# A gated attention and mixture-of-experts kernel on one core: zero products ahead of the first projections, later clears, deviation and local weights moved on VectorE

## The chip, the cores and the metric

One core of one Trainium2 chip runs the kernel in one launch. The time is that of the device in microseconds, the median of three runs. The profile is one more execution, recorded by the hardware profiler. Engines are named as in the profile: PE is TensorE (matrix products; PEld are its weight loads), DVE is VectorE, ACT is ScalarE, POOL is GpSimd, SP is SyncE, which issues the DMAs.

## The reference, cut to what matters

```python
x  = hidden                                   # (2, 1024, 128) fp32
xn = layernorm(x)
s  = xn + global_latent_attn(rmsnorm(xn, n1)) # 16 query heads, 4 key/value heads of 8, causal
s  = s  + local_gqa_attn(rmsnorm(s, n2))      # the same heads, window of 32 keys
y  = moe(xn)                                  # router: top 4 of 8 experts, softmax over the chosen four
                                              # expert: gate and up (2 x 256), clipped, SwiGLU, down
out = x + s * silu(y)
```

Each attention projects q, k and v, turns q and k (rope), brings each head's q and k to root-mean-square 1, and takes softmax(q k / sqrt(8)) v, then an output projection. The global attention's k and v come from a latent: k = (x kv_down) k_up, and the kernel folds kv_down and k_up (and v_up) into one 128 x 64 weight at its start.

## The kernel before

**Stages.** There are two batches of 1024 tokens; each is projected in two halves of 4 tiles of 128 tokens. `qh` counts halves: 0 and 1 are batch 0 for the global attention, 2 and 3 batch 1, 4 to 7 the same for the local one. A half passes through steps with names: `stats` (mean and variance, and the deviation's argument: for layernorm and rmsnorm at once), `std` (inverse square root by Newton steps), `norm` (x normalised), `xT` (four transposes on TensorE and one copy from PSUM to SBUF), `project0` and `project1` (two tiles each: the product with `wproj_g`, 200 columns of q, k, v and router logits, on TensorE, and the eviction to `qk` and `v` on VectorE, lines 1151 and 1153), `low` (`xl`, line 1212: what the fp16 copy `xh` of xT leaves out), `swap`, `squares`, `sum`, `newton1`, `newton2`, `rotate` (rope and the head norms, VectorE), `split`, `copies` (fp16 high and low parts of q and k into `stk`), `turn` (DMA transposes of `stk` into `qkT`, issued by SP).

**Prologue.** SP issues all loads in one order: x of the first half, constants and global weights, x of the second half, then 2 MB of gate and up weights in four loads, biases, 1 MB of down weights, local weights, x of batch 1. TensorE waits for the first eight small loads, transposes `kv_down` and the router weight (lines 557, 558), then transposes x of half 0, multiplies `kvdT` with `kvu` (step `P`, line 562) and projects half 0 (line 631). VectorE in step `P` copies the two transposes out, scales the query weights (line 1064) and the key/value weight (line 1335). Then the expert weights: steps `W` n transpose four 128 x 128 blocks at a time (line 579), ScalarE copies them out as fp16 `guh` (line 872), step `V` subtracts that again with a product (line 587), and ScalarE writes the rest, `gul` (line 881); the last four groups are the down weights (line 876). They go through three banks of PSUM in turn, `RING` (banks 4, 5, 6). These steps are spread among the rotation steps of half 0.

**Attention.** A unit is one query tile against one key tile. Step `G` u issues the scores of unit u + 1 on TensorE (for a diagonal unit ahead of them eight products that hide later keys, line 663; then four score products, line 676) and the exponentials of unit u on ScalarE (two of 128 x 1024, line 916). Step `PV` issues the products with v (line 689) of unit u - 2; VectorE copies their sum out behind a query tile's last one (line 1273). `G` -1 issues only the scores of unit 0. Steps of the other halves stand between the units.

**Order.** `schedule()` writes one list of steps. Each engine walks it and issues what is its own, so the list is each engine's program order, and semaphores join the engines. In the prologue the order is written by hand: half 0 up to `turn` (with `xl` and the logits of half 0 in it), `std` and `norm` of half 1, the last weights step (biases, `gub`, and local weights `wproj_l` on VectorE), four steps `K` (TensorE alone: products of 512 columns that nobody reads, line 596, which keep it busy), `G` -1, and `xT` of half 1. The first `G` 0 follows. `project0` of half 1 stands behind `G` 0; its part on ScalarE is `xh` (line 901), between the exponentials of unit 0 and unit 1. TensorE's `xT` of half 1 waits for the norm and for `gub`.

**GpSimd.** It clears `kz` and `v` of batch 0 and the ends of `qkT` (lines 978 to 981), builds the matrices `far`, `later`, `sooner`, `hides`, `query` and `minus`, waits until half 0 is normed (`s_xn`), clears `kz` and `v` of batch 1 (lines 1007 to 1009) and builds the band mask (`wide` in `xsq`, and `outside`, lines 1013 to 1019).

**Names.** `link` makes an operation raise a semaphore that the same engine then waits for. `s_zero` counts the clears and masks; `s_pev` counts evicted projections (half 0: 1 and 2); `s_pw` products of the weights' preparation; `s_pe_` their evictions.

Of the kernel before, what the change touches and what calls it, by code (L numbers as in the profile page):

```python
# [51 lines left out]

KEPT_BUSY = 4
CLEARED, BANDED = 10, 9
# [25 lines left out]
def schedule():  # L80
# [17 lines left out]
    def Q(qh, first="stats", last="kz"):  # L98
        return [("Q", qh, k) for k in Q_STEPS[Q_STEPS.index(first):Q_STEPS.index(last) + 1]]
# [13 lines left out]
    steps += spread(Q(0, "swap", "sum") + Q(0, "newton1", "rotate"), weights[:-1])  # L113
    steps += Q(0, "split", "turn") + Q(1, "std", "norm") + weights[-1:] + [("K", n) for n in range(KEPT_BUSY)] + [("G", -1)] + Q(1, "xT", "xT")

# [55 lines left out]
    u = 4  # L171
# [49 lines left out]
def gated_attention_moe_kernel(nc, hidden, n1, n2, g_wq, g_kvd, g_ku, g_vu, g_wo, l_wq, l_wk, l_wv, l_wo,  # L221
# [8 lines left out]
    with ctx:  # L230
# [303 lines left out]
        def _(pe):  # L534
# [11 lines left out]
            def value_bank_evacuated():  # L546
# [6 lines left out]
                if results_out[0]:  # L553
                    pe.wait_ge(s_yd, results_out[0])

            pe.wait_ge(s_prep, 8 * 16)
            nc.tensor.transpose(SIDE[0:32, 0:128], kvd[:, :], ident).then_inc(s_pw, 1)
            nc.tensor.transpose(SIDE[:, 192:192 + E], rw_in[:, :], ident[0:E, 0:E]).then_inc(s_pw, 1)

            def first_weights():  # L560
                pe.wait_ge(s_pe_, 2)
                nc.tensor.matmul(SIDE[:, 128:192], kvdT[:, :], kvu[:, :], start=True, stop=True).then_inc(s_pw, 1)

            def weights(n):
# [17 lines left out]
            def low_weights(n):  # L582

                if n == 0:
# [3 lines left out]
                                 skip_group_check=True).then_inc(s_sub, 1)  # L588

            def keep_busy(n):  # L590

                if n == 0:
                    pe.wait_ge(s_th, 1)
                    pe.wait_ge(s_zero, 7)
                    pe.wait_ge(s_pev, 2)
                nc.tensor.matmul(PAIR[0][:, 0:512], far[:, :], guh[:, 0:4, :], start=True, stop=True)

# [247 lines left out]
            def y_back(g, k):  # L845
                if k == 1:
                    for i, at in result_parts(g):
# [10 lines left out]
            steps = {"P": first_weights, "Q": qkv, "R": router, "G": global_step, "PV": values_step, "S": local_scores, "L": local_step, "F": ffn, "Y": y_back,  # L858
                     "W": weights, "V": low_weights, "K": keep_busy}
            for kind, *args in SCHEDULE:  # L860
# [108 lines left out]
        def _(pool):  # L969
# [35 lines left out]

            pool.wait_ge(s_xn, 1)
            nc.gpsimd.memset(kz[:, 1, :, :].bitcast(fp32), 0.0).then_inc(s_zero, 1)
            link(nc.gpsimd.memset(v[:, 1, :, :, :], 0.0))
            nc.gpsimd.memset(v[:, 1, :, :, HD:HD + 1], 1.0).then_inc(s_zero, 1)

            def band_mask():
# [9 lines left out]

            def global_step(u):
                if u == BANDED:
                    band_mask()

            steps = {"G": global_step}
            for kind, *args in SCHEDULE:
                if kind in steps:
                    steps[kind](*args)


        @block.vector
        def _(dve):
# [34 lines left out]
            def weights(n):  # L1068
                if n == NW:
                    dve.wait_ge(s_pw, 4)  # L1070
                    bT = SIDE[:, 256:256 + 4 * E].rearrange("p (e m) -> p e m", m=4)
                    nc.vector.tensor_scalar(gub[:, :, 0:IT], bT[:, :, 0:IT], ALPHA, None, ALU.mult).then_inc(s_pe_, 1)
                    nc.vector.tensor_scalar(gub[:, :, IT:2 * IT], bT[:, :, IT:2 * IT], ACC, ACC, ALU.mult, ALU.add).then_inc(s_pe_, 1)
                    dve.wait_ge(s_att, 6 * 16)
                    projection_weights("l")
                    nc.vector.tensor_scalar(wproj["l"][:, H * HD:PROJ], wkv_in[:, :], norm_w["l"][:, 0:1], None, ALU.mult) \
                        .then_inc(s_pe_, 1)

# [14 lines left out]
            def qkv(qh, k):  # L1093
# [4 lines left out]
                if k == "stats" and ph == "g":  # L1098
                    dve.wait_ge(s_x[qh], 16)
                    for i, t in enumerate(ts):  # L1100
                        last = nc.vector.bn_stats(stats[:, i, :], xs[:, b, t, :])
                    link(last)
                    for i in range(HT):
                        last = nc.vector.bn_aggr(mv[:, i, :], stats[:, i, :])
                    link(last)
                    link(nc.vector.tensor_scalar(rs[:, qh % 2, 2, :], mv[:, :, 1], LN_EPS, ROOT, ALU.add, ALU.mult))

                    link(nc.vector.reciprocal(rs[:, qh % 2, 3, :], rs[:, qh % 2, 2, :]))
                    link(nc.vector.tensor_tensor(rs[:, qh % 2, 3, :], rs[:, qh % 2, 3, :], mv[:, :, 1], ALU.mult))
                    link(nc.vector.tensor_scalar(rs[:, qh % 2, 3, :], rs[:, qh % 2, 3, :], ROOT * ROOT, ROOT * RMS_EPS, ALU.mult, ALU.add))  # L1110
# [92 lines left out]
                if ph == "g":  # L1203
                    if k == "turn" and qh == 0:
# [3 lines left out]
                                                ALU.add).then_inc(s_lgs, 2)  # L1208
                    if k == ("turn" if qh == 0 else "low"):
                        dve.wait_ge(s_xh, qh + 1)  # L1210
# [117 lines left out]
            def first_weights():  # L1328
# [7 lines left out]

            steps = {"P": first_weights, "Q": qkv, "R": router, "G": global_step, "PV": values_step, "L": local_step, "F": ffn,
                     "W": weights, "O": result}
# [42 lines left out]
```

## Time and profile before

| | |
|---|---|
| median of 3 runs | 376.48 us (376.35 to 376.55) |
| the profiled execution: its time, its span | 376.39 us, 374.5 us |
| PE busy | 342.2 us (91%) |
| DVE busy | 297.8 us (80%) |
| ACT busy | 242.4 us (65%) |
| POOL busy | 11.4 us (3%) |
| chain of waits, by engine | PE 65%, ACT 14%, DVE 14%, issue 6%, DMA 1% |

Busy time is that of the hardware profiler; a busy engine need not be at its peak. Times of rows are counted from the span's start. In a timeline a row can be several instructions in a row of the same kind (x4): its length runs from the first one's start to the last one's end, and neighbours can overlap in it. `[0.42 <-DVE x]` says that the engine was idle for 0.42 us ahead of it and what it waited for. The chain of waits runs back from the last instruction to what released each.

### The profile page before, as it was taken

The page shows a single profiled execution, that of the slowest core. Times are in us where ns is not written, and L with a number is a line of the kernel's source. Part 1 is how long each engine was busy: PE and PEld are TensorE (multiplying, and loading weights), DVE is VectorE, ACT ScalarE, POOL GpSimd, SP SyncE. Part 2 cuts the span into 40 slices and gives each one's busy share as a digit, 9 for nine tenths or more (in the row PEclk, how much of TensorE's full clock was granted, in tenths as well). Part 3 has the DMA queues.
Part 4 walks back from the last instruction along what each step waited for, and adds up shares of the span by engine and source line. Part 5 has one row for each costly group of instructions (what it writes and reads, how often), then busy time and mean ns, then how long its engine had stood idle before and what let it go on. Part 6 is the DMA issues. An engine that isn't in the chain of part 4 may idle for free.

```text
span 374.5 us, 6138 instructions
## 1 busy us (share of the span) xinstructions
PE 342.2 (91%) x2181; PEld 156.7 (42%) x2181; DVE 297.8 (80%) x715; ACT 242.4 (65%) x306; POOL 11.4 (3%) x30
## 2 busy tenths in 40 slices
PE   1888899999999999989999899999999999999995
PEld 1653233223223333224455445555445554545552
DVE  5987986787774785886999997799995986859774
ACT  1589998999989999995272453624437263463631
POOL 8400000000000000000000000000000000000000
PEclk9999999999999999999999999999999999999999
DMA  5940170002011032088202251030133510301000
GB/s 146 312 119 6 41 256 3 0 19 54 0 38 35 2 52 37 4 205 103 15 8 112 38 109 53 3 112 1 42 49 70 178 45 3 112 0 30 1 0 28
DMA packets 54429, 22.82 MB, mean 61 GB/s; under 512 B 40128, under 2 KB 50032, under 8 KB 54144
## 3 DMA queue, kind: packets, MB, share of 16 engines
q1 hardware_dynamic: 54400, 22.44, 25.0%
q8 instruction: 17, 0.28, 0.3%
q14 instruction: 12, 0.10, 0.1%
HBM read 13.16 MB, written 1.11 MB: 38 GB/s over the span
## 4 chain that ended last, share of the span: by engine, by line
PE 65%; ACT 14%; DVE 14%; issue 6%; DMA 1%; DVEq 0%; ACTq 0%
PE ps L815 16%; PE ps L689 12%; PE ps L843 11%; ACT P L916 7%; PE ps L676 5%; PE ps L631 3%; PE ps L775 3%; PE ps L704 2%; DVE P L1303 2%; ACT L944 2%; DVE P L1312 2%; PE ps L663 2%; ACT P L944 1%; PE ps L758 1%; PE ps L756 1%
## 5 line engine op out<-in xcount | busy, mean ns | idle before, releaser
L916 ACT ACTIVATE P<-ps 128x1024 f32<-128x1024 f32 x144 | 134.7, 1043 | 7.6 <-PE ps L676 7.4
L944 ACT ACTIVATE P<-ps,gub 128x512 f32<-128x512 f32 x64 | 43.2, 686 | 60.3 <-PE ps L815 59.2
L689 PE MATMUL ps<-P,v 128*32 128x512 f32 x576 | 76.3, 604 | 0.4 <-DVE oT L1273 0.2
L843 PE MATMUL ps<-P,dnT 128*128 128x512 f32 x128 | 65.5, 595 | 0.0
L1303 DVE TENSOR_SCALAR P<-ps,gub 128x512 f32<-128x512 f32 x64 | 47.7, 746 | 12.1 <-PE ps L815 12.1
L815 PE MATMUL ps<-xh,guh 128*128 128x512 f16 x128 | 48.7, 381 | 6.0 <-ACT P L944 4.4
L1312 DVE SCALAR_TENSOR_TENSOR P<-P,wb 128x512 f32<-128x512 f32 x64 | 43.7, 683 | 6.3 <-ACT P L944 6.1
L815 PE MATMUL ps<-xl,guh 128*128 128x512 f16 x128 | 48.5, 379 | 0.0
L815 PE MATMUL ps<-xh,gul 128*128 128x512 f16 x128 | 48.5, 379 | 0.0
L1315 DVE SCALAR_TENSOR_TENSOR P<-P 128x512 f32<-128x512 f32 x64 | 44.3, 692 | 2.2
L676 PE MATMUL ps<-qkT 32*128 32x512 f16 x288 | 28.5, 383 | 7.2 <-ACT P L916 7.1
L676 PEld LDWEIGHTS ps<-qkT 32*128 32x128 f16 x288 | 8.0, 90 | 57.3 <-ACT P L916 53.8
L843 PEld LDWEIGHTS ps<-P,dnT 128*128 128x128 f32 x128 | 23.9, 190 | 12.2 <-issue 2.0
L815 PEld LDWEIGHTS ps<-xh,guh 128*128 128x128 f16 x128 | 12.5, 98 | 24.9 <-issue 9.4
L927 ACT ACTIVATE P<-ps 128x512 f32<-128x512 f32 x32 | 17.4, 595 | 6.1 <-PE ps L758 6.1
L934 ACT ACTIVATE oT<-ps 128x512 f32<-128x512 f32 x8 | 4.8, 597 | 24.3 <-PE ps L780 24.3
L815 PEld LDWEIGHTS ps<-xh,gul 128*128 128x128 f16 x128 | 12.5, 98 | 15.1
L815 PEld LDWEIGHTS ps<-xl,guh 128*128 128x128 f16 x128 | 12.5, 98 | 14.4 <-issue 9.9
L689 PEld LDWEIGHTS ps<-P,v 128*32 128x32 f32 x576 | 11.5, 108 | 15.6 <-issue 10.5
L1273 DVE COPY oT<-ps 128x512 f32<-128x512 f32 x16 | 11.0, 690 | 6.7 <-PE ps L689 6.7
L756 PE MATMUL ps<-outside,far 128*128 128x256 f16 x64 | 14.8, 273 | 0.0
L758 PE MATMUL ps<-qkT,kz 128*128 128x256 f16 x64 | 14.8, 273 | 0.0
(157 smaller groups left out, 414.8 us busy)
## 6 DMA issues: line engine op xcount, KB each, us to landing
wb<-combine_rows SPq DMA_DIRECT2D x8, 1024.0 KB, 5.9
P<-_L_ffn_gate_up_proj_dram SPq DMA_DIRECT2D x4, 512.0 KB, 6.6
vb<-kz SPq DMA_DIRECT2D x2, 1024.0 KB, 5.6
xs<-in_L_attn_hidden_dram SPq DMA_DIRECT2D x4, 256.0 KB, 3.9
P<-in_L_ffn_down_proj_dram SPq DMA_DIRECT2D x1, 1024.0 KB
qkT<-stk SPq DMA_TRANSPOSE x32, 2.5
kz<-qkT SPq DMA_DIRECT2D x16, 32.0 KB, 2.0
vb<-v SPq DMA_DIRECT2D x32, 9.0 KB, 1.9
```

Of the source, the lines that this page charges most:

```text
L676: last = nc.tensor.matmul(banks[c], kT[32 * c:32 * c + 32, b, kt * 128:(kt + 1) * 128], qT[32 * c:32 * c + 32, b, :, t * 128:(t + 1) * 128 ...
L689: last = nc.tensor.matmul(OB[32 * c:32 * c + 32, :], v[:, b, kt, c, :], P[:, u % 4, c * 512:(c + 1) * 512], start=first, stop=u in ENDS)
L756: nc.tensor.matmul(s[:, i * J * QW:(i + 1) * J * QW], far[:, :], band, start=True, stop=False)
L758: last = nc.tensor.matmul(s[:, i * J * QW:(i + 1) * J * QW], kz[:, b, 4 * t + 2 * half + i, :], qT[:, b, :, at:at + QW], start=False, stop ...
L815: last = nc.tensor.matmul(RING[m % 3], w[:, 4 * e + quarter, :], src[:, b, x0:x0 + CH], start=(w, src) == (guh, xh), stop=w is gul)
L843: nc.tensor.matmul(Y, dnT[:, r, :], up[:, m % 4, :], start=False, stop=r == E * IT - 1).then_inc(s_dn, 1)
L916: nc.scalar.activation(P[:, u % 4, part * 1024:(part + 1) * 1024], PAIR[(2 * u + part) % 3], ACT.Exp, scale=EXP_SCALE).then_inc(s_ex, 1)
L927: nc.scalar.activation(local_p(lt)[:, 2 * half:2 * half + 2, :, :].rearrange("p a j q -> p (a j q)"), LS[n % 2], ACT.Exp, scale=EXP_SCALE) ...
L944: nc.scalar.activation(act_in[:, n % 4, :], RING[(2 * n) % 3], ACT.Silu, scale=ALPHA / ACC, bias=gub[:, e, i:i + 1]).then_inc(s_gs, 1)
L1303: nc.vector.tensor_scalar(up[:, n % 4, :], RING[(2 * n + 1) % 3], gub[:, e, IT + i:IT + i + 1], ACC * (1.0 + LIMIT), ALU.add, ALU.min).the ...
L1312: nc.vector.scalar_tensor_tensor(a, a, SILU_MAX, wb[:, r // IT, :], ALU.min, ALU.mult).then_inc(s_gw_, 1)
L1315: nc.vector.scalar_tensor_tensor(up[:, m % 4, :], up[:, m % 4, :], ACC * (1.0 - LIMIT), a, ALU.max, ALU.mult).then_inc(s_a, 1)
```

## The change

- TensorE: once the first clear (`kz` of batch 0) is done it issues 14 products of that cleared tile (128 x 128 fp16 weights, 512 columns, all zero) into bank 6, `RING[2]`, before it waits for the small loads; 4 more behind the two small transposes, ahead of the transposes of x; 2 more behind the key/value product, ahead of the projection of half 0. Nobody reads them.
- The four steps `K` go.
- GpSimd: the band mask comes right behind `minus`; then a wait for the first evicted projection (`s_pev` 1), and the clears of `kz` and `v` of batch 1 behind it. It no longer walks the list.
- VectorE, half 1: the four operations of the deviation (lines 1106 to 1110) move from `stats`, ahead of the eviction of half 0's projection, to `std`, behind half 0's `turn`.
- VectorE, half 0: `xl` moves from `turn` to a step `low` behind the biases.
- VectorE: local weights move from the last weights step to a step `P2` behind `xT` of half 1.

```diff
-    steps += Q(0, "split", "turn") + Q(1, "std", "norm") + weights[-1:] + [("K", n) for n in range(KEPT_BUSY)] + [("G", -1)] + Q(1, "xT", "xT")
+    steps += Q(0, "split", "turn") + Q(1, "std", "norm") + weights[-1:] + Q(0, "low", "low") + [("G", -1)] + Q(1, "xT", "xT") + [("P2",)]
...
+            def zero_products(count):
+
+                for _ in range(count):
+                    nc.tensor.matmul(RING[2], kz[:, 0, 0, :], kz[:, 0, 1:5, :], start=True, stop=True)
+
+            pe.wait_ge(s_zero, 1)
+            zero_products(14)
             pe.wait_ge(s_prep, 8 * 16)
             nc.tensor.transpose(SIDE[0:32, 0:128], kvd[:, :], ident).then_inc(s_pw, 1)
             nc.tensor.transpose(SIDE[:, 192:192 + E], rw_in[:, :], ident[0:E, 0:E]).then_inc(s_pw, 1)
 
+            zero_products(4)
+
             def first_weights():
                 pe.wait_ge(s_pe_, 2)
                 nc.tensor.matmul(SIDE[:, 128:192], kvdT[:, :], kvu[:, :], start=True, stop=True).then_inc(s_pw, 1)
+                zero_products(2)
...
-            def keep_busy(n):
-
-                if n == 0:
-                    pe.wait_ge(s_th, 1)
-                    pe.wait_ge(s_zero, 7)
-                    pe.wait_ge(s_pev, 2)
-                nc.tensor.matmul(PAIR[0][:, 0:512], far[:, :], guh[:, 0:4, :], start=True, stop=True)
...
-            pool.wait_ge(s_xn, 1)
-            nc.gpsimd.memset(kz[:, 1, :, :].bitcast(fp32), 0.0).then_inc(s_zero, 1)
-            link(nc.gpsimd.memset(v[:, 1, :, :, :], 0.0))
-            nc.gpsimd.memset(v[:, 1, :, :, HD:HD + 1], 1.0).then_inc(s_zero, 1)
-
...
+            band_mask()
+            pool.wait_ge(s_pev, 1)
+            nc.gpsimd.memset(kz[:, 1, :, :].bitcast(fp32), 0.0).then_inc(s_zero, 1)
+            link(nc.gpsimd.memset(v[:, 1, :, :, :], 0.0))
+            nc.gpsimd.memset(v[:, 1, :, :, HD:HD + 1], 1.0).then_inc(s_zero, 1)
...
-                    dve.wait_ge(s_att, 6 * 16)
-                    projection_weights("l")
-                    nc.vector.tensor_scalar(wproj["l"][:, H * HD:PROJ], wkv_in[:, :], norm_w["l"][:, 0:1], None, ALU.mult) \
-                        .then_inc(s_pe_, 1)
+
+            def second_weights():
+                dve.wait_ge(s_att, 6 * 16)
+                projection_weights("l")
+                nc.vector.tensor_scalar(wproj["l"][:, H * HD:PROJ], wkv_in[:, :], norm_w["l"][:, 0:1], None, ALU.mult) \
+                    .then_inc(s_pe_, 1)
...
                         last = nc.vector.bn_aggr(mv[:, i, :], stats[:, i, :])
                     link(last)
+                if k == ("std" if qh == 1 else "stats") and ph == "g":
                     link(nc.vector.tensor_scalar(rs[:, qh % 2, 2, :], mv[:, :, 1], LN_EPS, ROOT, ALU.add, ALU.mult))
...
-                    if k == ("turn" if qh == 0 else "low"):
+                    if k == "low":
                         dve.wait_ge(s_xh, qh + 1)
```

## Rows read from the trace of the kernel before

**Rows 1.** page: granted clock in slices (2), one group (5).
```profile
PEclk9999999999999999999999999999999999999999
...
L916 ACT ACTIVATE P<-ps 128x1024 f32<-128x1024 f32 x144 | 134.7, 1043 | 7.6 <-PE ps L676 7.4
```

**Rows 2.** timeline, TensorE: start, us, engine, line, operation, out<-in, idle before.
```profile
7.55 0.40 PE L557 MATMUL ps<-k,kvd 128*32 128x128 f32 x1 [7.55 <-DMA rb<-n_L_ffn_router_bias_dram]
...
8.57 1.12 PE L614 MATMUL ps<-k,x 128*128 128x128 f32 x4 [0.42 <-DVE x L1115]
...
9.62 0.69 PE L562 MATMUL ps<-kvu,kvdT 32*128 32x64 f32 x2
...
10.78 3.01 PE L631 MATMUL ps<-wproj_g,xT 128*128 128x200 f32 x8 [0.47 <-DVE wproj_g L1335]
...
13.58 1.91 PE L579 MATMUL ps<-k,P 128*128 128x128 f32 x8
...
16.29 0.66 PE L579 MATMUL ps<-k,P 128*128 128x128 f32 x4
```

**Rows 3.** timeline, VectorE, GpSimd and ScalarE, 0 to 28 us.
```profile
0.80 1.80 POOL L978 MEMSET kz<- 128x2048 f32 x1 [0.29 <-POOLq L1371]
...
7.40 1.12 DVE L1115 TENSOR_SCALAR x<-xs,mv,rs 128x128 f32<-128x128 f32 x4
...
8.58 1.80 POOL L1007 MEMSET kz<- 128x2048 f32 x1 [0.43 <-DVE x L1115]
...
8.71 1.76 DVE L1064 TENSOR_SCALAR wproj_g<-on,n1w 128x128 f32<-128x128 f32 x1
...
9.73 0.60 ACT L895 ACTIVATE xT<-ps 128x512 f32<-128x512 f32 x1 [7.64 <-PE ps L614]
...
10.35 0.28 DVE L1335 TENSOR_SCALAR wproj_g<-ps,n1w 128x64 f32<-128x64 f32 x1
...
11.44 0.38 DVE L1104 BATCH_NORM_AGGREGATE mv<-stats 128x2 f32<-128x6 f32 x4
...
13.89 0.49 DVE L1151 TENSOR_TENSOR qk<-ps,rs 128x320 f32<-128x320 f32 x1 [0.39 <-PE ps L631]
...
14.30 0.21 DVE L1153 TENSOR_TENSOR v<-ps,rs 128x64 f32<-128x64 f32 x1
...
27.16 0.28 DVE L1064 TENSOR_SCALAR wproj_l<-on,n2w 128x128 f32<-128x128 f32 x1
```

**Rows 4.** timeline, where the second exponential step is prepared.
```profile
23.75 0.68 DVE L1212 SCALAR_TENSOR_TENSOR xl<-xT,xh 128x512 f16<-128x512 f32 x1
...
24.35 0.16 DVE L1046 TENSOR_SCALAR rs<-rs 128x8 int32<-128x8 int32 x1
...
26.84 1.94 ACT L916 ACTIVATE P<-ps 128x1024 f32<-128x1024 f32 x2 [1.01 <-PE ps L676]
...
27.39 0.63 PE L614 MATMUL ps<-k,x 128*128 128x128 f32 x4 [0.58 <-DVE gub L1073]
...
28.05 0.69 DVE L1134 COPY xT<-ps 128x512 f32<-128x512 f32 x1 [0.45 <-PE ps L614]
...
28.77 0.63 ACT L901 ACTIVATE xh<-xT 128x512 f16<-128x512 f32 x1
...
29.84 0.17 DVE L1149 TENSOR_TENSOR lg<-ps,rb 128x16 f32<-128x16 f32 x1 [1.10 <-PE ps L631]
```

**Rows 5.** timeline, TensorE at its high level.
```profile
30.79 0.94 PE L631 MATMUL ps<-wproj_g,xT 128*128 128x200 f32 x4
...
24.91 1.03 PE L596 MATMUL ps<-guh,far 128*128 128x512 f16 x4
```

**Rows 6.** four deviation operations: stretch, VectorE busy, clock, DMA share, GB/s.
```profile
4.85:5.68 0.83, 0.68 (x4) 1.00 0.33 81
```

**Rows 7.** landing of first gate weights; stretch 21 to 22 us by engine.
```profile
DMA to landing us min/median/max: 4.9/4.9/4.9
...
21.00:22.00 1.00, 0.86 (x6) 0.51 (x5) 0.93 (x7) 1.00 (x4) 0.00 (x0) 1.00 0.02 6
```

More of the change, by code:

```diff
@@ L51 @@
 ENDS = {u: UNITS[u][0] * T + UNITS[u][1] for u in range(NU) if u + 1 == NU or UNITS[u + 1][:2] != UNITS[u][:2]}
-KEPT_BUSY = 4
 CLEARED, BANDED = 10, 9
@@ L858, in _ @@
             steps = {"P": first_weights, "Q": qkv, "R": router, "G": global_step, "PV": values_step, "S": local_scores, "L": local_step, "F": ffn, "Y": y_back,
-                     "W": weights, "V": low_weights, "K": keep_busy}
+                     "W": weights, "V": low_weights}
             for kind, *args in SCHEDULE:
@@ L1020, in band_mask @@
                     pool.wait_ge(s_band, c + 1)
[L1022 to L1029, printed above, removed]
+            band_mask()
[3 more added lines that the diff above has]
+            nc.gpsimd.memset(v[:, 1, :, :, HD:HD + 1], 1.0).then_inc(s_zero, 1)
         @block.vector
@@ L1335, in first_weights @@
                 nc.vector.tensor_scalar(wproj["g"][:, H * HD:PROJ], SIDE[:, 128:192], norm_w["g"][:, 0:1], None, ALU.mult).then_inc(s_pe_, 1)
-            steps = {"P": first_weights, "Q": qkv, "R": router, "G": global_step, "PV": values_step, "L": local_step, "F": ffn,
+            steps = {"P": first_weights, "P2": second_weights, "Q": qkv, "R": router, "G": global_step, "PV": values_step, "L": local_step, "F": ffn,
                      "W": weights, "O": result}
```

## Prediction

> **What bounds the kernel now.** I read the page first. Its engine table and its groups say that the attention phase moves at ScalarE's pace: 144 exponentials of 1043 ns make 134.7 us, with 7.6 us of idle time in all before them [rows 1]. The diff touches only the prologue, so the question is how much earlier that chain of exponentials starts, and whether it then runs on. For that I read the timeline of all engines from 0 to 32 us. The reader is to see three links in it.
>
> First link: TensorE waits for its inputs until 7.55, does its two small transposes, turns x (8.57), forms the key/value weight (9.62) and projects the first half from 10.78 [rows 2]. Second: VectorE evicts the projection from 13.89 and is done at 14.30 + 0.21 = 14.51 [rows 3]; from there it works without a break (rotation, norms, the fp16 parts, then `xl`, the deviation, the norm and the biases of the second half). Third: the first exponentials end at 26.84 + 1.94 = 28.78, the copy of the second half's xT at 28.05 + 0.69 = 28.74, and `xh`, which stands on ScalarE between the first and the second exponential step and needs that copy, starts at 28.77 [rows 4]. These two ends lie 0.04 us apart, so both paths bound the prologue: the one over TensorE and ScalarE, and the one over VectorE. Only what shortens the later of the two counts.
>
> **TensorE's two speeds.** The page grants the clock in full everywhere (all nines) [rows 1], yet the durations have two levels, 1.2 and 2.4 GHz. Four projection products take 0.94 us at 30.79, the last 0.33 behind steps of 0.20 [rows 5]; eight at 10.78 take 3.01, steps of about (3.01 - 0.54) / 7 = 0.35 [rows 2]. Transposes of gate weights step at about 0.21 at 13.58 (eight in 1.91) and 0.13 at 16.29 (four in 0.66) [rows 2]. So the engine works at the low level until the end of that first group, 15.5, and at the high one from 16.3; it had then worked without a break since 10.78, 5.5 us, and with breaks since 7.55. At the high level the first projection would take 0.33 + 7 x 0.20 = 1.74 instead of 3.01: 1.27 us less, all of it on both paths. That is what the zero products can bring.
>
> **The change, part by part.** The profiled execution took 376.39 us, its span 374.5, the rest (1.9) lies around it; the median of the runs is 376.48. I take changes of the span one to one.
>
> (a) Fourteen zero products of 512 columns. They may start when the first clear ends, 0.80 + 1.80 = 2.60 [rows 3]. One steps at (1.03 - 0.38) / 3 = 0.217 at the high level [rows 5], so 0.43 at the low one. If the clock rises after 5.45 us of them, as it did here behind the continuous stretch, that is at 8.1: 12.7 products by then, 1.3 more take 0.28, end at 8.4. The two small transposes follow, some 0.4 at the high level, to 8.8; before they ended near 8.15. VectorE reads them only after the norm of x, which ends at 7.40 + 1.12 = 8.52 [rows 3], so 0.3 of this delay tells.
>
> (b) Four more: 0.87, to 9.6. Then the four transposes of x, 0.63 as at 27.39 [rows 4], to 10.2 (before 9.69). The copy of xT by ScalarE takes 0.60 [rows 3] and ends at 10.8, not 10.33. The key/value product: 0.69 at the low level [rows 2], some 0.4 now, to 10.6; VectorE's scaling of it, 0.28 [rows 3], to 10.93. Two zero products lie beside that, to 11.05. So projection starts at 11.05 instead of 10.78, 0.27 late.
>
> (c) Projection and eviction. Behind the start the old order needed 14.51 - 10.78 = 3.73 us. Less 1.27: 2.46. Does VectorE keep up? The second half's statistics ended at 11.44 + 0.38 = 11.82, 1.2 behind the scaling (10.63) [rows 3], and the four operations of the deviation that followed are moved away; it is free at 12.15, the first pair's eviction takes 0.63, to 12.8, just when the second pair is projected (12.79). It keeps up. End: 11.05 + 2.46 = 13.5, so 1.0 us earlier.
>
> (d) The clears of the second batch go behind the first eviction. Before, the 1.80 us clear began at 8.58 and VectorE's scaling of the query weights, which takes 0.28 alone at 27.16, took 1.76 at 8.71 and ended just behind the clear [rows 3]. That one is gone from there, but the scaling was not last: it ended at 10.47 and the key/value product at 10.31. With (b) the product is last anyway; value of this part between 0 and 0.15, I take 0. The band mask's operations, now at that place, are shorter than the clear and can hold the scaling for a part of that only, which is hidden behind the product of (b). The clears themselves, now about 12.8 to 15.9, lie beside products of two tensors and a reduction. The Trainium skill, "SBUF — State Buffer", section "Who interferes with whom", says that an operation with two inputs in SBUF is held only by GpSimd work that reads SBUF, and a clear only writes. By that this costs nothing. The trace shows no product of two tensors beside a clear; its nearest row is the scaling that the first clear held, by 1.76 - 0.28 = 1.5 us [rows 3]. So the bounds are 0 and 1.5; I take 0, since none of the three kinds now beside the clears (products of two tensors, the eviction into `v`, a reduction) is that of the scaling.
>
> (e) Deviation of the second half behind the turn: four operations, 0.83 us from the first's start to the next's [rows 6]. `xl` leaves that place, where the next operation began 24.35 - 23.75 = 0.60 later [rows 4]. It goes behind the biases, beside the transposes of x (0.63), for which VectorE sat idle 0.45 before the copy [rows 4]: hidden. Local weights go behind the copy, some 0.45, in front of an eviction for which VectorE waited 1.10 [rows 4]: hidden. But before, they stood in front of the copy inside the same wait, so nothing is won. Sum +0.22 on VectorE's path.
>
> (f) No filling products: 4 x 0.217 = 0.87 off TensorE's path to the first scores [rows 5]. The first exponentials then start about 1.0 + 0.2 (the first low weights' product at the high level) + 0.87 = 2.1 earlier. But `xh` stands behind them and waits for the copy on VectorE's path, which comes only 1.0 - 0.22 = 0.8 earlier. This gain is idle time of ScalarE in front of `xh`, some 1.3 us. Bounds: 0 and 0.87.
>
> Loads: the first gate weights landed 4.9 us behind their issue, 10.4 [rows 7], ahead of the projection's new end 12.8. From 21 on almost nothing is moved [rows 7]; the down weights are turned in the 2 us ahead of the filling products (24.91), so they are still there in time. The queue itself is not touched, only its transposes start 1.0 earlier, about when the last loads end.
>
> **Sum:** -1.27 + 0.27 + 0.22 = -0.8; with a little for (d) and for an earlier rise I take -0.9: span 373.6, time 375.6. The hold of the attention phase does not give it back, since its steps (scores, evictions, VectorE's chain) all hang behind the second exponential step and move with it.
>
> **Where the rise comes** decides the rest. At 6.0: eight products low, six high, end 7.4; the transposes stay at 7.55, project at 10.3: 1.27 + 0.48 - 0.22 = 1.5 less, 374.9. At 9.5: fourteen end at 8.65, transposes 9.2, project at 11.6: 0.2 less, 376.2. The Trainium skill, "TensorE: Matmul & The Clock Gate", Part 1, says that the monitor runs free of the kernel, so that the rise comes at another place from run to run; by it these values would scatter between runs, and the median lie between. No run here shows that scatter: the three times lie within 0.2 us.
>
> **Rivals.** (1) The zero products delay more than they win. They stand in front of the small transposes and of x; if the clock is still low when they are done, fourteen end at 8.65, transposes 9.25, four more 10.95, x 12.05, product 12.7, and with the rise at 13 projection starts at 13.4: 13.4 + 2.46 = 15.9, 1.35 late, +0.22: 378.0. It decides from a rise later than 10, where start 11.85 eats the gain. For it: here the high level came 8.7 us behind the first product, which would be 11.3 and give 377.1. Against: two breaks lay in those 8.7 us. (2) The rise comes between 9 and 10, or the clears cost a few tenths: no change, 376.2. (3) The filling products' time is won too, because the copy's path is shorter than I have it (VectorE's small chain, the wait of TensorE for the biases): up to 0.87 more, 374.3.
>
> **Chances.** Forecast (0.75 to 1.6 less) 0.58; rival 3 0.07; rival 2 0.19; rival 1 0.16. A change of under 0.2%, 0.75 us, can't be told from none. Faster 0.65, same 0.19, slower 0.16. The range reaches from rival 3 to the near part of rival 1: 374.3 to 377.2.
>
> **What would show it.** Projection products of 0.33 us ahead of 13 us, not 0.54; their first start near 11.0; eviction ending near 13.5; ScalarE idle for some 1.3 us in front of `xh`, which starts near 28.0; the scaling of the query weights under 0.6 us; rotation operations beside the late clears as long as before. A projection start later than 11.9, or clears that hold VectorE, would make it wrong.

## The result and the profile after

The changed kernel takes 375.52 us (median of ten runs, 375.25 to 376.93), the kernel before 376.33 (ten runs, 376.09 to 376.55); ratio 0.9981, 95% interval 0.9973 to 0.9990. It is 0.8 us faster, by about as much as was forecast. The profiled execution took 375.54, its span is 373.7 (374.5 before).

TensorE's timeline of the changed kernel (start, us, engine, line, operation, out<-in, count, idle time before):

```profile
2.65 6.03 PE L558 MATMUL ps<-kz 128*128 128x512 f16 x14 [2.65 <-POOL kz L979]
...
8.52 0.27 PE L563 MATMUL ps<-k,kvd 128*32 128x128 f32 x1
...
8.88 1.04 PE L558 MATMUL ps<-kz 128*128 128x512 f16 x4
...
9.75 0.60 PE L615 MATMUL ps<-k,x 128*128 128x128 f32 x4
...
10.28 0.43 PE L570 MATMUL ps<-kvu,kvdT 32*128 32x64 f32 x2
...
11.18 1.59 PE L632 MATMUL ps<-wproj_g,xT 128*128 128x200 f32 x8
...
24.33 0.40 PE L677 MATMUL ps<-qkT 32*128 32x512 f16 x4
26.58 0.63 PE L615 MATMUL ps<-k,x 128*128 128x128 f32 x4 [1.85 <-DVE gub L1066]
```

The fourteen zero products step at about 0.42 us all the way ((6.03 - 0.6) / 13 is 0.42, with an estimated 0.6 for the last; about twice the 0.217 of [rows 5]); the small transpose behind them takes 0.27, not the 0.40 of [rows 2]. So in this execution TensorE came to its high level only near 8.5, when they were done. The projection starts at 11.18, 0.40 later than in [rows 2], but takes 1.59 instead of 3.01. Behind the first scores TensorE is idle for 1.85 us; before it was 0.58 [rows 4]. That row matters later.

VectorE, GpSimd and ScalarE of the same execution:

```profile
9.26 0.27 DVE L1057 TENSOR_SCALAR wproj_g<-on,n1w 128x128 f32<-128x128 f32 x1
...
10.75 0.28 DVE L1331 TENSOR_SCALAR wproj_g<-ps,n1w 128x64 f32<-128x64 f32 x1 [1.22 <-PE ps L570]
...
13.00 1.80 POOL L1020 MEMSET kz<- 128x2048 f32 x1 [2.43 <-DVE v L1149]
13.29 0.21 DVE L1149 TENSOR_TENSOR v<-ps,rs 128x64 f32<-128x64 f32 x1
...
13.54 0.49 DVE L1158 TENSOR_TENSOR rtmp<-qk,k 128x320 f32<-128x320 f32 x1
...
24.76 1.94 ACT L917 ACTIVATE P<-ps 128x1024 f32<-128x1024 f32 x2
...
27.97 0.63 ACT L902 ACTIVATE xh<-xT 128x512 f16<-128x512 f32 x1 [1.27 <-DVE xT L1130]
```

The scaling of the query weights takes 0.27 instead of 1.76 [rows 3]; the first half is evicted at 13.50 instead of 14.51; the first exponentials start 2.08 earlier than in [rows 4]; and `xh` only 0.80 earlier, because ScalarE now waits 1.27 us for VectorE's copy of xT. From there on the exponentials of the two kernels lie about 0.8 us apart (28.50 and 29.31, then 46.38 and 47.21), and so do the ends of the spans.

### The profile page after: what moved, and what is told of

Read it like the earlier page. It is cut to its first block, busy times and chain, and to the rows that moved or that the text cites. A ratio compares the mean times of both kernels' runs of the same rounds, so it can differ in the third digit from the quotient of the medians.

```text
span 373.7 us, 6169 instructions
## 1 busy us (share of the span) xinstructions
PE 345.0 (92%) x2197; PEld 156.2 (42%) x2197; DVE 296.1 (79%) x715; ACT 242.4 (65%) x306; POOL 11.4 (3%) x30
## 4 chain that ended last, share of the span: by engine, by line
PE 67%; DVE 16%; ACT 11%; issue 6%; POOL 0%; DVEq 0%; ACTq 0%; POOLq 0%
PE ps L816 16%; PE ps L690 13%; PE ps L844 11%; ACT P L917 6%; PE ps L677 5%; PE ps L776 3%; PE ps L632 3%; PE ps L705 2%; DVE P L1299 2%; ACT L945 2%; DVE P L1308 2%; PE ps L664 2%; PE ps L558 2%; ACT P L945 1%; PE ps L759 1%
```

## Experiments

Three theories went into the first four. **A:** what counts is VectorE's path to the copy of the second half's xT; filling products cost nothing, since they lie on the shorter path. **B, C:** the shorter projection is worth its own length wherever VectorE's work stands (B); the gain is the 0.87 us of the filling products (C).

### Without the zero products

```diff
-            pe.wait_ge(s_zero, 1)
-            zero_products(14)
...
-            zero_products(4)
...
-                zero_products(2)
```

> The changed kernel without its zero products; all else as changed. Theory A (VectorE's path from the scaling of the key/value weight to the copy of the second half's xT sets the start of the second exponential step): projection starts at 10.8 with products of 0.54 us, eviction ends at 14.5 instead of 13.5, the copy ends near 28.9 instead of 27.9; time 376.5, about 1.0 above the changed kernel and 0.2 above the kernel before. Rival C (the gain is that of the filling products that went, 0.87 us): time stays near 375.5.

Measured: 377.32 us (twelve runs, 376.44 to 378.78), ratio 1.0027 (1.0012 to 1.0042): slower than the kernel before, and 0.8 more than A said. The runs fall in groups. For a run that was not profiled, the mean granted clock tells whether the clock fell; none of the kernel before's is below 0.996. Four runs have a mean granted clock of 0.999 or 1.000 and spans of 374.7 to 374.8, just what A said. Four have 0.992 to 0.995 and 375.4 to 375.7, and four 0.991 and 376.8 to 376.9. The profile is of a run of this last kind. Its stretches (us, then busy time of PE, PEld, DVE, ACT, POOL with counts, granted clock, DMA share, GB/s), and from its timeline a projection in it:

```profile
26.00:28.00 2.00, 0.46 (x4) 0.42 (x4) 1.96 (x8) 1.64 (x2) 0.00 (x0) 1.00 0.63 143
28.00:29.00 1.00, 1.00 (x14) 0.42 (x12) 0.79 (x2) 0.07 (x1) 0.00 (x0) 0.85 0.20 43
29.00:30.00 1.00, 1.00 (x6) 0.82 (x3) 0.26 (x2) 1.00 (x2) 0.00 (x0) 0.50 0.00 0
```

```profile
27.54 0.63 PE L610 MATMUL ps<-k,x 128*128 128x128 f32 x4 [1.88 <-DVE gub L1061]
...
29.18 1.70 PE L627 MATMUL ps<-wproj_g,xT 128*128 128x200 f32 x4
```

The granted clock fell to 0.50 (1.2 GHz), which no row of the kernel before shows. TensorE had been idle for 1.88 us up to 27.54; the fall comes at about 28.7 (0.85 granted in the stretch 28 to 29), when it was at work again. Four projection products take 1.70 there, 0.94 at the high level [rows 5]. Neither theory had this.

### The kernel before without its filling products

```diff
-    steps += Q(0, "split", "turn") + Q(1, "std", "norm") + weights[-1:] + [("K", n) for n in range(KEPT_BUSY)] + [("G", -1)] + Q(1, "xT", "xT")
+    steps += Q(0, "split", "turn") + Q(1, "std", "norm") + weights[-1:] + [("G", -1)] + Q(1, "xT", "xT")
```

> The kernel before without its four filling products; nothing else changed. Theory A: first exponentials start 0.9 earlier (26.0), ScalarE then sits idle 0.9 us in front of xh, the time stays at 376.3 (within 0.1). Rival C: 375.5.

Measured: 376.32, ratio 1.0000 (0.9988 to 1.0012). ScalarE's timeline:

```profile
25.83 1.94 ACT L916 ACTIVATE P<-ps 128x1024 f32<-128x1024 f32 x2 [0.15 <-PE ps L676]
...
28.72 0.63 ACT L901 ACTIVATE xh<-xT 128x512 f16<-128x512 f32 x1 [0.95 <-DVE xT L1134]
```

The first exponentials are 1.0 earlier, and the time waits in front of `xh`: A holds and C falls. But two of the eleven runs have a lower clock, 0.994 and 0.991, and spans of 375.2 and 376.7 against 374.5 in eight others. (The eleventh, 374.8 at a clock of 1.000, is nothing new: the kernel before has such spans at a full clock too.) TensorE's idle stretch behind the first scores had grown to 1.53 us:

```profile
27.32 0.63 PE L614 MATMUL ps<-k,x 128*128 128x128 f32 x4 [1.53 <-DVE gub L1073]
```

### The kernel before with the zero products

```diff
...
+            pe.wait_ge(s_zero, 1)
+            zero_products(14)
             pe.wait_ge(s_prep, 8 * 16)
...
+            zero_products(4)
...
+                zero_products(2)
```

> The kernel before with the 14 + 4 + 2 zero products added; nothing else changed. Theory A: projection at the high level from 11.2, ended near 12.8, but VectorE is held by statistics and deviation (2.1 us behind the scaling at 10.75) and evicts only until 14.35, so of 1.27 us of shorter products 0.15 is left: 376.2. Rival B (the shorter products are worth their 1.27 less the later start of 0.4, wherever VectorE's work stands): 375.4 to 375.5.

Measured: 375.36, ratio 0.9975 (0.9965 to 0.9984), the number of B. The timeline says why (TensorE and VectorE):

```profile
7.72 0.27 PE L564 MATMUL ps<-k,kvd 128*32 128x128 f32 x1
...
8.64 1.75 DVE L1074 TENSOR_SCALAR wproj_g<-on,n1w 128x128 f32<-128x128 f32 x1
...
9.95 0.45 DVE L1345 TENSOR_SCALAR wproj_g<-ps,n1w 128x64 f32<-128x64 f32 x1
...
10.56 1.59 PE L641 MATMUL ps<-wproj_g,xT 128*128 128x200 f32 x8
...
12.35 0.49 DVE L1161 TENSOR_TENSOR qk<-ps,rs 128x320 f32<-128x320 f32 x1
...
13.29 0.21 DVE L1163 TENSOR_TENSOR v<-ps,rs 128x64 f32<-128x64 f32 x1
```

The clock rose earlier here: the fourteen were done at 7.7, not 8.5, and projection started at 10.56, where I had put 11.2 from the changed kernel's profile. It ended at 12.15, but the first eviction came at 12.35, behind statistics and deviation, and ended at 13.50. A had this end 3.6 us behind the scaling of the key/value weight (14.35 - 10.75); 9.95 + 3.6 is 13.55. So A's chain fits and A's time of 376.2 was off by the start of that chain; with it put right A and B come to the same time, and this run doesn't separate them (the deviation's run below does). The zero products alone bring 1.0 us. That is more than the whole change.

### The changed kernel with the filling products put back

```diff
-    steps += Q(0, "split", "turn") + Q(1, "std", "norm") + weights[-1:] + Q(0, "low", "low") + [("G", -1)] + Q(1, "xT", "xT") + [("P2",)]
+    steps += Q(0, "split", "turn") + Q(1, "std", "norm") + weights[-1:] + Q(0, "low", "low") + [("K", n) for n in range(4)] + [("G", -1)] + Q(1, "xT", "xT") + [("P2",)]
...
```

The cut part puts `keep_busy` back as it was in the kernel before.

> The changed kernel with the four filling products put back ahead of the first scores. Theory A: first exponentials 0.87 later (25.6), ScalarE's idle time in front of xh shrinks from 1.27 to 0.4, time as the changed kernel, 375.5 (within 0.1). Rival C: 376.4.

Measured: 374.76 (five runs, clocks 0.998 to 1.000), ratio 0.9957 (0.9944 to 0.9969). Four products that nobody reads make the changed kernel 0.8 us faster; neither A (375.5) nor C (376.4) had that. Two theories could say so. **D:** without them the clock falls in TensorE's idle stretch in most runs. **E:** these runs only had an earlier rise at the start.

### The changed kernel once more

The kernel is the changed one, unedited.

> The changed kernel itself, once more, for another profile and more runs. Theory D (TensorE stands idle for 1.9 us behind the first scores, and without the filling products its clock falls there in most runs): median 375.5, most runs with a mean granted clock of 0.991 to 0.995, and a profile of such a run shows a stretch near 26 to 34 us granted at 0.5 with the second half's projection at 0.5 us a product. Rival E (the 0.75 us between the changed kernel and the one with the filling products put back is a luckier moment of the clock's rise): the clock shows no fall, and the spread of times matches that of the other kernel.

Measured: 375.70 (375.13 to 377.06), ratio 0.9988 (0.9978 to 0.9998). Stretches of this profile, and ScalarE's and TensorE's timelines:

```profile
24.00:26.00 2.00, 0.27 (x3) 0.30 (x4) 1.93 (x9) 1.83 (x2) 0.00 (x0) 1.00 0.50 114
27.00:28.00 1.00, 0.99 (x6) 0.80 (x3) 0.44 (x3) 0.88 (x2) 0.00 (x0) 0.58 0.00 0
28.00:34.00 6.00, 5.75 (x31) 2.39 (x30) 2.63 (x8) 4.48 (x6) 0.00 (x0) 0.50 0.00 0
34.00:36.00 2.00, 1.50 (x16) 0.26 (x12) 1.48 (x3) 2.00 (x3) 0.00 (x0) 1.00 0.00 0
```

```profile
2.66 5.17 PE L558 MATMUL ps<-kz 128*128 128x512 f16 x14 [2.66 <-POOL kz L979]
...
10.32 1.59 PE L632 MATMUL ps<-wproj_g,xT 128*128 128x200 f32 x8
...
25.73 0.63 PE L615 MATMUL ps<-k,x 128*128 128x128 f32 x4 [1.87 <-DVE gub L1066]
...
27.12 0.63 ACT L902 ACTIVATE xh<-xT 128x512 f16<-128x512 f32 x1 [1.28 <-DVE xT L1130]
...
32.94 13.06 ACT L917 ACTIVATE P<-ps 128x1024 f32<-128x1024 f32 x14 [1.52 <-PE ps L677]
47.75 2.86 ACT L917 ACTIVATE P<-ps 128x1024 f32<-128x1024 f32 x3 [1.74 <-PE ps L677]
```

Here the rise came early: the fourteen took 5.17 and not 6.03, projection started at 10.32 and `xh` at 27.12, 0.85 earlier than in the first profile. And yet the span is 375.1, 1.4 longer. The clock stood at 0.50 from 27.2 (0.58 granted in the stretch 27 to 28) to 34, falling 1.4 us after TensorE had gone back to work at 25.73, and the exponentials waited 1.52 us for scores where they ran on before. Of the 22 runs of the changed kernel, six have a clock of 0.999 or more (spans 373.3 to 373.7), eleven 0.992 to 0.995 (373.4 to 374.1), five 0.991 (374.9 to 375.2). By their mean, the clock fell in 16 of 22; one of these is the profile shown here. D holds for this profile. E explains the spread in the start, not this fall; but it is not done with, since the six runs whose clock held have spans of a late start and none as low as those of the kernel with the filling products (372.8 to 373.0 in four of five).

### Four products behind the first scores

The diff is against the kernel with the filling products in front of the scores.

```diff
-    steps += Q(0, "split", "turn") + Q(1, "std", "norm") + weights[-1:] + Q(0, "low", "low") + [("K", n) for n in range(4)] + [("G", -1)] + Q(1, "xT", "xT") + [("P2",)]
+    steps += Q(0, "split", "turn") + Q(1, "std", "norm") + weights[-1:] + Q(0, "low", "low") + [("G", -1)] + [("K", n) for n in range(4)] + Q(1, "xT", "xT") + [("P2",)]
...
-                    pe.wait_ge(s_th, 1)
-                    pe.wait_ge(s_zero, 7)
-                    pe.wait_ge(s_pev, 2)
-                nc.tensor.matmul(PAIR[0][:, 0:512], far[:, :], guh[:, 0:4, :], start=True, stop=True)
+                    pe.wait_ge(s_te, NW)
+                nc.tensor.matmul(PAIR[2][:, 0:512], far[:, :], guh[:, 0:4, :], start=True, stop=True)
```

> The changed kernel with the four products of 512 columns put back behind the first scores, into TensorE's idle stretch (they wait for the last weights' eviction). Theory D: the clock holds, mean granted clock 0.998 or above, time 374.8; scores and exponentials of the first unit start as early as in the changed kernel, ScalarE idle 1.27 us in front of xh. Rival E: as the changed kernel, 375.5. Rival C (filling products cost their time): 375.5 or more.

Measured: 374.59 (five runs, clocks 0.997 to 1.000), ratio 0.9957 (0.9945 to 0.9968). TensorE's and ScalarE's timelines, and then one stretch:

```profile
2.65 4.50 PE L558 MATMUL ps<-kz 128*128 128x512 f16 x14 [2.65 <-POOL kz L985]
...
23.76 1.04 PE L603 MATMUL ps<-guh,far 128*128 128x512 f16 x4
25.68 0.63 PE L621 MATMUL ps<-k,x 128*128 128x128 f32 x4 [0.89 <-DVE gub L1072]
...
27.07 0.63 ACT L908 ACTIVATE xh<-xT 128x512 f16<-128x512 f32 x1 [1.28 <-DVE xT L1136]
27.61 16.58 ACT L923 ACTIVATE P<-ps 128x1024 f32<-128x1024 f32 x18
```

```profile
28.00:34.00 6.00, 4.78 (x41) 1.54 (x40) 4.36 (x11) 6.00 (x8) 0.00 (x0) 1.00 0.00 0
```

This profile and the one above are twins: `xh` starts at 27.07 here and at 27.12 there, after the same 1.28 us of waiting. Then one runs eighteen exponentials on end and has a span of 372.9, the other loses its clock and has 375.1. So that fall cost 2.2 us. The four products lie in idle time: projection, `xh` and the wait in front of it stand where they do without them.

### Deviation early

The base of this run and of the next is the changed kernel with the filling products in front of the scores (374.76).

```diff
-                if k == ("std" if qh == 1 else "stats") and ph == "g":
+                if k == "stats" and ph == "g":
```

> The changed kernel with the filling products put back in front of the scores (base 374.8) and the four operations of the second half's deviation back in the statistics. Theory A: VectorE is busy from the scaling on, so the eviction ends 0.8 later (13.3 with an early rise) and the norm of the second half as before: time 374.8, within 0.15. Rival B (the eviction's end is what counts): 375.6.

Measured: 374.85, ratio 0.9961 (0.9948 to 0.9974), against 374.76 of its base. Its lowest span is 373.0, that of the base 372.8. A holds and B (375.6) falls: once VectorE is busy without a break from the scaling on, it matters little on which side of the eviction the four operations stand. By the lowest spans, moving them was worth 0.2; two of the five runs are at 375.46 and 375.75, the second of them the profiled one, with a late rise (projection at 11.26).

### `xl` early

```diff
-                    if k == "low":
+                    if k == ("turn" if qh == 0 else "low"):
...
-    steps += Q(0, "split", "turn") + Q(1, "std", "norm") + weights[-1:] + Q(0, "low", "low") + [("K", n) for n in range(4)] + [("G", -1)] + Q(1, "xT", "xT") + [("P2",)]
+    steps += Q(0, "split", "turn") + Q(1, "std", "norm") + weights[-1:] + [("K", n) for n in range(4)] + [("G", -1)] + Q(1, "xT", "xT") + [("P2",)]
```

> The same base (374.8) with the first half's xl back at the turn, ahead of the norm of the second half. Theory A: 0.60 us more on VectorE's path, and the copy of xT then waits for TensorE's transposes with nothing beside them: 375.4. Rival C: 374.8, since VectorE's work ahead of the norm is not the bound.

Measured: 376.00 (twelve runs, 375.10 to 378.09), ratio 0.9994 (0.9977 to 1.0012), more than A said. Six runs have clocks of 0.997 or more and spans of 373.4 to 373.6, 0.6 above the base's 372.8: this is the price of `xl`, as expected. The other six have 0.991 to 0.994 and 374.9 to 376.4. The granted clock in slices of 9.4 us, TensorE's timeline and ScalarE's of one of those (0.994, 374.9):

```profile
PEclk9998999999999999999999999999999999999999
...
27.10 0.63 PE L623 MATMUL ps<-k,x 128*128 128x128 f32 x4 [1.60 <-DVE gub L1074]
...
28.61 1.54 PE L640 MATMUL ps<-wproj_g,xT 128*128 128x200 f32 x4
...
33.38 12.94 ACT L925 ACTIVATE P<-ps 128x1024 f32<-128x1024 f32 x14 [0.60 <-PE ps L685]
```

With `xl` in front, the norm is later and TensorE waits 1.60 us behind the scores, though the filling products stand ahead of them. Work moved on VectorE reached TensorE's clock. The clock stood at 0.50 from 28.7 to 32.2 here, about half as long as in the profile of the changed kernel, and the exponentials waited 0.60 us where they waited 1.52 there. This rise at the start was a late one (the fourteen took 5.95, projection started at 11.10), so a late rise doesn't keep the clock from falling.

### Clears early

The base of this run and of the three that follow is the kernel with the four products behind the first scores (374.59).

```diff
-            band_mask()
-            pool.wait_ge(s_pev, 1)
+            pool.wait_ge(s_xn, 1)
             nc.gpsimd.memset(kz[:, 1, :, :].bitcast(fp32), 0.0).then_inc(s_zero, 1)
...
+            band_mask()
```

> The changed kernel with the four products behind the first scores (base 374.6), and GpSimd's clears of the second batch back ahead of the band mask, at the norm of x. Theory A: the scaling of the query weights takes 1.75 us instead of 0.33 and ends near 10.4, and the scaling of the key/value weight, which would otherwise start near 9.8, comes up to 0.5 later in runs with an early rise of the clock and not later in runs with a late one: 374.7 to 375.1. Rival F (the clears' place is worth nothing, as the prediction has it): 374.6.

Measured: 375.28 (375.00 to 375.80), ratio 0.9969 (0.9958 to 0.9980), against 374.59 of the base. VectorE's timeline and TensorE's:

```profile
8.85 1.61 DVE L1063 TENSOR_SCALAR wproj_g<-on,n1w 128x128 f32<-128x128 f32 x1
...
10.34 0.28 DVE L1337 TENSOR_SCALAR wproj_g<-ps,n1w 128x64 f32<-128x64 f32 x1
10.77 1.59 PE L638 MATMUL ps<-wproj_g,xT 128*128 128x200 f32 x8
```

The hold is back, but in this profile it costs the start nothing. The fourteen zero products took 5.61 here, 0.42 less than in the first profile of the changed kernel, and projection starts 0.41 earlier than there: the rise alone puts it at 10.77. With the same hold the kernel before with the zero products projected at 10.56; there it stretched the scaling of the key/value weight from 0.28 to 0.45. Lowest spans are 373.3 and 372.8, 0.5 apart, which is what A said for an early rise, and no run of the six is under 375.00, where four of the base's five are at 374.52 to 374.82. So the clears' place costs something, and the prediction took it as worth nothing; that the hold is what costs it is not shown. The median is 0.2 above A's range, and the rise's moment differs between the two sets of runs, which six and five runs don't average out.

### Without the four, and with the statistics in VectorE's idle time

```diff
-            zero_products(4)
```

> The same base (374.6) without the four zero products ahead of the transposes of x. Theory A: x is normed near 8.5, its transposes start there and not at 8.85 (early rise) or 9.75 (late rise): 0.3 to 0.9 less, 374.2 and a smaller spread. Rival G (the four hold the clock): projection of the first half in part at 0.54 us a product, 374.6 or more.

Measured: 374.48 (374.45 to 374.76), ratio 0.9949 (0.9935 to 0.9962); four of five spans are 372.6. A's 374.2 is missed by 0.3: the gain over the base is small (0.1), but the spread is nearly gone. TensorE's timeline:

```profile
8.61 0.66 PE L619 MATMUL ps<-k,x 128*128 128x128 f32 x4 [0.48 <-DVE x L1115]
...
10.09 1.59 PE L636 MATMUL ps<-wproj_g,xT 128*128 128x200 f32 x8
```

x is transposed when it is normed (8.61), and no longer behind the zero products. The four were not needed to hold the clock (rival G): the projection took 1.59, at the high level.

```diff
                 projection_weights("g").then_inc(s_pe_, 1)
+                token_stats(1)
                 dve.wait_ge(s_pw, 3)
...
-                if k == ("std" if qh == 1 else "stats") and ph == "g":
+                if k == "stats" and ph == "g":
```

`token_stats(1)` holds the four `bn_stats` operations of the second half, which no longer stand in `stats`.

> The same base (374.6), with the second half's statistics (four operations, 0.86 us) on VectorE ahead of the scaling of the key/value weight, where it sits idle 0.8 us, and the deviation back behind the aggregation, ahead of the first eviction. Theory A: the projection starts at most 0.1 later, the eviction ends 0.1 later, the deviation's 0.83 us is gone from the path behind the turn: 373.8 to 373.9. Rival H (the path behind the turn is no longer VectorE's, but TensorE's or ScalarE's): 374.4 to 374.6.

Measured: 374.21 (373.94 to 374.64), ratio 0.9942 (0.9929 to 0.9954). 0.4 less than the base, where 0.7 to 0.8 was expected; H, at 374.4 to 374.6, fits no better. In the profiled run projection started at 10.69, 0.4 later than in the base's profile, and the path behind was 0.8 shorter all the same: from the projection's start to `xh` it is 15.98 (26.67 - 10.69), 16.79 in the base (27.07 - 10.28).

Both together:

> Both together: the second half's statistics ahead of the scaling of the key/value weight, and no zero products ahead of the transposes of x; the four products of 512 columns behind the first scores stay. Theory A: the statistics end near 9.9, the scaling follows at once, projection starts near 10.3 whatever the moment of the clock's rise; 0.3 to 0.4 less than the one with the statistics alone (374.2): 373.7 to 373.9, spread under 0.4. Rival H (the path moved to TensorE's or ScalarE's work ahead of the first exponentials): 374.2.

Measured: 374.10 (373.86 to 374.32), ratio 0.9937 (0.9923 to 0.9950), the fastest here: 2.4 us less than the kernel before, 1.4 less than the changed one. VectorE's, TensorE's and ScalarE's timelines:

```profile
8.71 0.28 DVE L1336 COPY kvdT<-ps 32x128 f32<-32x128 f32 x1 [0.19 <-PE ps L564]
...
9.18 0.85 DVE L1096 BATCH_NORM_STATS2 stats<-xs 128x6 f32<-128x128 f32 x4
...
10.07 0.28 DVE L1341 TENSOR_SCALAR wproj_g<-ps,n1w 128x64 f32<-128x64 f32 x1
...
10.50 1.59 PE L636 MATMUL ps<-wproj_g,xT 128*128 128x200 f32 x8 [0.34 <-DVE wproj_g L1341]
...
26.48 0.63 ACT L906 ACTIVATE xh<-xT 128x512 f16<-128x512 f32 x1 [0.47 <-DVE xT L1139]
```

It missed its 373.7 to 373.9 by 0.2, and its spread of under 0.4 (0.46): the fourteen still end late (8.4), VectorE waits for the small transpose, and TensorE now waits 0.34 for the scaling. The next bound is that chain again.

## Why the prediction came out as it did

**By its steps.** In the profile of the changed kernel nearly all of them stand where they were put: projection at 11.18 (11.05 forecast), 1.59 long (1.74), evicted at 13.50 (13.5), ScalarE idle 1.27 (1.3) in front of `xh` at 27.97 (28.0), the clears free of charge, local weights hidden, span 0.8 shorter (0.8 to 0.9). From the scaling at 10.75 to the end of the eviction VectorE has no gap, so its own chain sets that end, and a projection of 1.59 instead of 1.74 brings nothing more. The two paths that end 0.04 us apart, and the rule that only the later counts, were right: the filling products off the shorter path brought 0.00 in the kernel before.

**The step that failed is (f).** It priced the filling products as 0.87 us of TensorE and bounded their going by "0 and 0.87", never a loss. It named the idle time that arises for ScalarE and did not ask what arises on TensorE: with 0.87 us less ahead of the scores, the engine waits 1.85 us for the norm of the second half. In 16 of 22 runs the mean clock is 0.995 or less, and the one of them that was profiled shows the fall to 0.50 and its price, 2.2 us. Put back, the four products bring 0.8 to 0.9 (in front) or 0.9 to 1.1 (behind the scores). The Trainium skill, "TensorE: Matmul & The Clock Gate", section "HAM oscillation — how this bites in real kernels", describes such a thing: a TensorE that waits between bursts of products is throttled again, and the next burst starts at the low clock. It speaks of longer waits than this one; here 1.87 us without work was enough for a fall from 1.00 to 0.50, and the trace decides. The prediction used that page only for the rise.

**And the sum of the other terms was undersized:** -0.8 forecast, -1.64 measured (376.40 to 374.76, with the filling products kept). The forecast took a rise at 8.1 and a start 0.27 late. The start moves with the rise: fourteen zero products took 6.03, 5.17 and 4.50 us in three profiles, and projection started at 11.18, 10.32 and 10.28. The prediction had this as a table (1.5, 0.8 or 0.2 us less), and the trace agrees with it and with the Trainium skill, "TensorE: Matmul & The Clock Gate", Part 1, that the rise comes at another place from run to run. By their spans, most runs had an earlier rise than the first profiled one: the zero products alone bring 1.04 in the median, and in the kernel with the filling products put back four of five spans are 372.8 to 373.0 and the fifth is 373.7.

The two misses have about one size and opposite signs. The ledger of medians: kernel before 376.4; zero products 375.36 (-1.04); moves on VectorE and GpSimd, filling products kept 374.76 (-0.60); filling products gone 375.52 and 375.70 (+0.8 to +0.9). The forecast of 375.6 met the sum. It did not meet its parts, and that they cancel is luck.

**The clears (d)** were put at 0. With a late rise that fits the profiles. With an early one they seem to be worth up to 0.5, by the lowest spans of one pair of kernels; no profile shows where that time goes. And no held product of two tensors is to be seen beside their new place: 0.49 at 13.54, under a clear that runs from 13.00 to 14.80. The Trainium skill, "SBUF — State Buffer", section "Who interferes with whom", is borne out at both places: the `tensor_scalar` is held (1.61 with the clears early, 0.26 to 0.34 with them late), the product of two tensors is not.

**What was left open.** The middle group of runs (clock 0.992 to 0.995) was not profiled for the changed kernel. Its price can be read where nothing else scatters, in the kernel without zero products: spans of 375.4 to 375.7 against 374.7 to 374.8; and the profile with `xl` early shows a fall of half the length at 0.994. In the changed kernel every run whose clock held has the span of a late rise. So there an early rise seems to go with a fall and a late one without, but this is read from spans alone, and with `xl` early it is the other way round: the fallen run that was profiled had a late rise, and those that held have spans of an early one. What ties the two moments together was not tried. So it is not shown either how much of the 0.8 to 0.9 us of the filling products is the fall itself, and how much goes with the moment of the rise. Local weights were not moved back by themselves.

## What to carry to other kernels

Before removing work that "only keeps the engine busy", look at the longest idle stretch it leaves on TensorE, not at the time it takes; if it must go, put it into that stretch. Where two paths end together, price each edit on both, and then ask what the new slack does to the engine that got it. A single profile shows one position of the clock's rise and one of its fall: read the granted clock of every run, and compare profiles that agree up to the point in question.

## What the runs showed of the hardware

- The granted clock in the profile's rows stands at 1.00 while TensorE still works at its low level at the start (products of 0.42 us a step between 2.65 and 8.5). It does show the later falls (0.50 from 27.2 to 34). Only the durations tell of the first.
- Idle stretches of TensorE behind the first scores, and how many runs had a mean clock of 0.995 or less: with 0.58 us (the kernel before) none of 68, with 0.84 (zero products added to it) two of eight, both at 0.995, with 0.88 to 1.02 (the four products kept, in front or behind, also with the clears early or without the four ahead of x) none of 21, with 1.53 two of eleven, with 1.60 six of twelve, with 1.85 to 1.88 24 of 34 (the changed kernel and the one without zero products together). The stretches are those of one profile each and no threshold: of the five runs with the deviation early, whose profile shows 0.18, one had a clock of 0.992.
- In all three profiles with a fall the clock fell not in the idle stretch but 1.2 to 1.7 us after it, with TensorE at work: idle to 25.73, 27.10 and 27.54, low from 27.2, 28.7 and 28.7.
- A low stretch of 6.8 us costs 2.2 us here, though ScalarE is the slower engine in that phase: scores and products with v in turn become the bound (waits of 1.52 and 1.74 us in front of exponentials, where the first profile has none and 1.30).
